# Expert choices in six parts between attention steps, with first steps inside the routing front, zeroes on another queue and rings of four in the expert blocks

## What was changed

- The zero fill of the sorted list is issued from ScalarE's queue behind the front instead of SyncE's.
- Steps 0 to 3 are called from the front's loops, behind batches 8, 10, 12 and 14, on all engines.
- `route` is cut into six parts, called behind VectorE's work of steps 4 to 9; the two matmuls that count (`counts`) come at the ends of steps 7 and 8, one bank each time, and the gate weights are divided in the last part.
- The scatter begins at step 9 instead of 3; the expert stage, which is placed relative to it, comes at step 33 instead of 27, and the combining batches follow it (the last one in steps 71 to 73 of 76).
- The rings of expert weights and of block rows have four places instead of three, and a block's rows are loaded three blocks ahead instead of two. Some semaphores are shared between batches.

```diff
-NX = 3
+NX = 4
...
-SC_FROM = 3
+EARLY = {8: 0, 10: 1, 12: 2, 14: 3}
+ROUTE_AT = {LAG["mx"] + k: k for k in range(6)}
+PX_AT = (LAG["mx"] + 3, LAG["mx"] + 4)
+SC_FROM = LAG["mx"] + 5
 SC_TILES = 3
 FFN_AT = SC_FROM + -(-NT // SC_TILES) + 2
 MOE_AT = tuple(FFN_AT + 1 + (b * 5) // 2 for b in range(NB))
...
 # sync: expert blocks
-                for j in range(NX):
+                for j in range(NX - 1):
                     block_in(j)
                 for j in range(NBLK):
-                    if j >= 1 and j + NX - 1 < NBLK:
+                    if j + NX - 1 < NBLK:
                         block_in(j + NX - 1)
...
-            attn_in(0)
-            sp.wait_ge(s["zt"], 1)
-            for k in range(ZDMAS):
-                sp.dma_start(xs_zero[k, :, :], zt[:, :]).then_inc(ld["zero"], 16)
...
 # every engine: the front's loop over b calls step(EARLY[b]), and then
-            for u in range(STEPS):
+            for u in range(len(EARLY), STEPS):
...
 # tensor
-            def counts():
+            def counts(k):
+                misc_wait(PX_AT[k], "p")
+                if k == 0:
+                    pe.wait_ge(s["sel"], 1)
+                which = (C_ONES, C_BEFORE)[k]
+                pe.matmul(misc, cst[:, which:which + P], sel[:, :, :].rearrange("p t e -> p (t e)"), start=True, stop=True)\
                     .then_inc(s["px_ps"], 1)
...
                 step(u)
+                for k in range(2):
+                    if u == PX_AT[k]:
+                        counts(k)
...
 # scalar, behind the front
+            act.wait_ge(s["zt"], 1)
+            for k in range(ZDMAS):
+                act.dma_start(xs_zero[k, :, :], zt[:, :]).then_inc(ld["zero"], 16)
...
 # vector: the chain's operations as before, under route(part), part 0 to 5
-            route()
+            def route(part):
+                if part == 0:
...
                 step(u)
+                if u in ROUTE_AT:
+                    route(ROUTE_AT[u])
```

More of the change, by code:

```diff
@@ L90 @@
 ROW_DMAS = 16 * 2 * TT
-NX = 3
+NX = 4
 NXT = 4
+NSC = 4
+SC_DMAS = 16 * 2 * TT
 PAD = NT // 2
@@ L237, in build @@
         s_x = [sem(f"s_x{i}") for i in range(NB)]
-        s_xw = [sem(f"s_xw{i}") for i in range(NB)]
+        s_xw = [sem(f"s_xw{i}") for i in range(NXT)]
         s_xa = [sem(f"s_xa{i}") for i in range(2)]
-        s_sc = [sem(f"s_sc{i}") for i in range(NB)]
+        s_sc = [sem(f"s_sc{i}") for i in range(NSC)]
         names = ("const_b", "later", "wcdT_ps", "wcdT", "fold_ps", "fold", "wst0", "wst", "wsth", "wstl", "wgv", "whh", "whl",
@@ L273, in misc_freed @@
         def misc_freed(u, slot):
-            order = ("m", "q", "pvT", "x")
+            order = ("m", "q", "pvT", "x", "p")
             k = u * len(order) + order.index(slot)
@@ L279, in misc_freed @@
                 pu, slot_ = k // len(order), order[k % len(order)]
+                if slot_ == "p":
+                    if pu in PX_AT:
+                        return [(s["pxr"], PX_AT.index(pu) + 1)]
+                    continue
                 what = XSLOT.get(pu % NJ) if slot_ == "x" else slot_
@@ L309, in _ @@
                         .then_inc(ld["ones"], 16)
[L310 to L314, removed]
             def attn_in(b):
-                sp.wait_ge(s_xw[b], 16)
+                sp.wait_ge(s_xw[b % NXT], 16 * (b // NXT + 1))
                 if b >= 2:
@@ L335, in block_in @@
                     sp.dma_start(xg[:, j % NX, :], xs_blk[j, :, :]).then_inc(s_xg[j % NX], 16)
-                for b in range(NB):
-                    sp.wait_ge(s_sc[b], 16 * 2 * TT)
-                    sp.wait_ge(s_xw[b], 16)
-                for j in range(NX):
+                for k in range(NSC):
+                    sp.wait_ge(s_sc[k], SC_DMAS * (NB // NSC))
+                for k in range(NXT):
+                    sp.wait_ge(s_xw[k], 16 * (NB // NXT))
+                for j in range(NX - 1):
                     block_in(j)
                 for j in range(NBLK):
-                    if j >= 1 and j + NX - 1 < NBLK:
+                    if j + NX - 1 < NBLK:
                         block_in(j + NX - 1)
@@ L346, in experts, with step @@
                     sp.dma_start(xs_blk[j, :, :], yo[:, j % 2, :, :].rearrange("p c d -> p (c d)")).then_inc(s_ys[j % 2], 16)
-            for u in range(STEPS):
-                if u == FFN_AT:
-                    experts()
+            def step(u):
                 b = at(u, "xa")
-                if b is not None and b >= 1:
+                if b is not None:
                     attn_in(b)
@@ L382, in _ @@
                         sp.dma_start(out_v[b, :, :, :], rows(b)).then_inc(s_out, 16)
+            for b in range(NB):
+                sp.wait_ge(s["xh"], b + 1)
+                sp.wait_ge(s["xl"], b + 1)
+                sp.dma_start(xhl[b, :, :, :].rearrange("r p t -> p r t"), xt[:, b % NXT, :, :].bitcast(F32))\
+                    .then_inc(s_xw[b % NXT], 16)
+                if b in EARLY:
+                    step(EARLY[b])
+            for u in range(len(EARLY), STEPS):
+                if u == FFN_AT:
+                    experts()
+                step(u)
             sp.wait_ge(s_out, 16 * NB)
@@ L584, in extra @@
                     if what == "kv":
+                        if b == 0:
+                            pe.wait_ge(s["wstl"], 1)
                         pe.wait_ge(s_xa[b % 2], 16 * (b // 2 + 1))
@@ L615, in step @@
                 pv(1)
-            for u in range(STEPS):
+            for b in range(NB + 2):
+                if b < NB:
+                    turn_x(b)
+                if b >= 2:
+                    logits(b - 2)
+                if b in EARLY:
+                    step(EARLY[b])
+            pe.wait_ge(s["const_b"], 2)
+            pe.wait_ge(s["v"], 1)
+            for u in range(len(EARLY), STEPS):
                 if u == FFN_AT:
                     experts(u)
-                if u == LAG["mx"]:
-                    counts()
                 step(u)
+                for k in range(2):
+                    if u == PX_AT[k]:
+                        counts(k)
         @block.scalar
@@ L639, in _ @@
             copy(whl[:, 0:RC], wgv[:, :]).then_inc(s["whh"], 1)
[L641 to L658, removed]
             def experts():
@@ L727, in step @@
                 if b is not None:
+                    act.wait_ge(s["gate"], 1)
                     act.wait_ge(s_gy[b % 3], 16 * 2 * TT * (b // 3 + 1))
@@ L734, in step @@
                     t.then_inc(s["m0"], 1)
-            for u in range(STEPS):
+            for b in range(NB):
+                act.wait_ge(s["xT_ps"], b + 1)
+                if b >= NXT:
+                    act.wait_ge(s_xw[b % NXT], 16 * (b // NXT))
+                    act.wait_ge(s["lg_ps"], b - NXT + 1)
+                copy(xt[:, b % NXT, 0, :], ps[:, PS_XT + b % 3, :]).then_inc(s["xh"], 1)
+                if b >= 2:
+                    act.wait_ge(s["xl"], b - 1)
+                copy(xc[:, b % 2, :], ps[:, PS_XT + b % 3, :]).then_inc(s["xc"], 1)
+                if b == 3:
+                    act.wait_ge(s["wst"], 1)
+                    copy(wsth[:, :, :], wst[:, :, :]).then_inc(s["wsth"], 1)
+                if b in EARLY:
+                    step(EARLY[b])
+            for k in range(NT * 2 * RC // T):
+                act.wait_ge(s["lg_ps"], (k + 1) * T // (2 * RC) // TT)
+                copy(lv[:, k * T // (2 * RC):(k + 1) * T // (2 * RC), :, :].rearrange("p t r c -> p (t r c)"), ps[:, PS_LG + k, :])\
+                    .then_inc(s["lv"], 1)
+            act.wait_ge(s["zt"], 1)
+            for k in range(ZDMAS):
+                act.dma_start(xs_zero[k, :, :], zt[:, :]).then_inc(ld["zero"], 16)
+            for u in range(len(EARLY), STEPS):
                 if u == FFN_AT:
@@ L739, in _ @@
                 step(u)
+                if ROUTE_AT.get(u) == 0:
+                    act.wait_ge(s["lt"], 1)
+                    act.activation(wr[:, :, :], wr[:, :, :], ACT.Exp).then_inc(s["rexp"], 1)
         @block.vector
@@ L787, in _ @@
                     normalise(b - 1)
[L789 to L833, removed]
-                then(dve.tensor_copy(held(0), ps[:, PS_PX + 1, :].rearrange("p (t e) -> p e t", e=E)))
-                for k in range(6):
-                    then(dve.tensor_tensor(held((k + 1) % 2), held(k % 2), held(k % 2, 1 << k), ALU.add))
-                total = cnt[:, 0, :, PAD + NT - 1:PAD + NT]
-                blocks, ends, start = (tb8[:, i, :] for i in range(3))
-                full = tb128[:, :].rearrange("p (e m) -> p e m", e=E)
-                then(dve.tensor_tensor(full, total.to_broadcast([P, E, NFULL]), over(cst[:, C_EDGE:C_EDGE + NFULL], 1, E), ALU.is_gt))
-                then(dve.tensor_reduce(blocks, full, AX_X, ALU.add))
-                sums = tb64[:, :].rearrange("p (e m) -> p e m", e=E)
-                then(dve.tensor_tensor(sums, cst[:, C_UPTO:C_UPTO + E * E].rearrange("p (e m) -> p e m", e=E),
```

(153 more changed lines are left out.)

10 lines of the change are left out of this document (5 added, 5 removed).

## The computation

```python
xn = layernorm(x)                                   # x: (16, 512, 128)
# attention: 16 heads of 8, one key and value head for all
latent = xn @ Wc_down                               # 128 -> 64
q = latent @ Wq_up                                  # 64 -> 16 heads x 8
k, v = split(latent @ Wkv_up)                       # 64 -> 8 + 8
att = softmax(causal(q @ k.T / sqrt(8)))
a = (att @ v) @ Wc_proj
# experts: 8, the best 2 for each row
w = softmax(xn @ Wg + bg)
top_w, top_idx = top_k(w, 2)
top_w = top_w / (top_w.sum() + 1e-8)
f = sum over the 2 chosen e: top_w[e] * (gelu(xn @ W1[e] + b1[e]) @ W2[e] + b2[e])   # 128 -> 512 -> 128
out = x + a + (layernorm(f) * gamma + beta)
```

## Where the time went without the edit

| what | before |
|---|---|
| median of 3 runs | 1198.75 us (1196.36 to 1202.86) |
| the profiled execution's own time | 1204.65 us |
| its span | 1202.9 us |
| TensorE busy (matmul) | 1087.5 us, 90% |
| VectorE busy | 711.0 us, 59% |
| ScalarE busy | 647.9 us, 54% |
| GpSimd busy | 517.9 us, 43% |
| TensorE busy, VectorE busy, 60 to 90 us | 8.5 us, 25.6 us |
| TensorE busy, VectorE busy, 110 to 130 us | 19.8 us, 16.1 us |
| TensorE busy, VectorE busy, 400 to 500 us | 93.9 us, 17.3 us |
| last VectorE addition of attention | 1199.45 us |

### Profiler output for the unedited kernel

The page is one execution under the profiler, slowest core; times in us unless marked ns, Lnnn a source line. Parts: engine busy times, 40 slices in busy tenths (PEclk is TensorE's granted clock), DMA queues, the critical chain, the costliest instruction groups (busy, mean ns, idle before and its releaser), DMA issues.

```text
span 1202.9 us, 22006 instructions
## 1 busy us (share of the span) xinstructions
PE 1087.5 (90%) x7147; PEld 704.4 (59%) x7147; DVE 711.0 (59%) x2962; ACT 647.9 (54%) x1274; POOL 517.9 (43%) x520
## 2 busy tenths in 40 slices
PE   4928999999979999999999999999998998999987
PEld 4914656666646666666666655555554655655554
DVE  7788777777731111111111577778786777778781
ACT  3403776666643333333233576676765666676655
POOL 8818676576411011011010153555545554556460
PEclk9987999999989999999999999899998999999999
DMA  8591121121133343344343411111111111111010
GB/s 241 214 371 49 58 75 51 53 75 53 42 102 124 137 150 128 133 150 137 124 149 121 139 30 38 52 29 55 36 43 52 34 48 35 47 52 36 20 29 19
DMA packets 68673, 106.22 MB, mean 88 GB/s; under 512 B 10881, under 2 KB 37953, under 8 KB 68561
## 3 DMA queue, kind: packets, MB, share of 16 engines
q1 hardware_dynamic: 54752, 64.95, 16.6%
q0 software_dynamic: 13808, 39.88, 10.0%
HBM read 59.14 MB, written 41.42 MB: 84 GB/s over the span
## 4 chain that ended last, share of the span: by engine, by line
PE 67%; DMA 10%; DVE 9%; POOL 4%; issue 4%; SPq 3%; ACT 3%; POOLq 0%; ACTq 0%; DVEq 0%
PE ps L507 14%; PE ps L469 12%; PE ps L548 11%; PE ps L523 11%; DMA xg<-xs 9%; PE ps L537 4%; POOL gy L1057 2%; PE ps L449 2%; DVE yo L879 2%; PE ps L575 2%; PE ps L390 2%; DVE mix L958 1%; PE ps L392 1%; PE ps L391 1%; ACT mix L732 1%
## 5 line engine op out<-in xcount | busy, mean ns | idle before, releaser
L906 DVE CUSTOM_DVE_ANT_0 masked<-later,ps 128x128 bf16<-128x128 f32 (+3 forms) x1024 | 445.9, 483 | 131.1 <-PE ps L507 125.4
L682 ACT ACTIVATE pp<-ps 128x512 f32<-128x512 f32 (+1 forms) x704 | 371.4, 559 | 227.1 <-PE ps L537 223.6
L507 PE MATMUL ps<-kpad,qs 128*128 128x512 f32 (+1 forms) x704 | 315.8, 452 | 52.9 <-DVE nm L906 27.9
L523 PE MATMUL ps<-qs,kpad 128*128 128x512 f32 (+3 forms) x1024 | 278.4, 324 | 0.1
L507 PEld LDWEIGHTS ps<-kpad,qs 128*128 128x128 f32 x704 | 136.9, 195 | 196.9 <-issue 87.6
L668 ACT ACTIVATE hb<-ps,wt 128x512 f32<-128x512 f32 x156 | 107.1, 687 | 200.7 <-PE ps L459 196.0
L523 PEld LDWEIGHTS ps<-qs,kpad 128*128 128x128 f32 x1024 | 185.7, 192 | 15.6 <-ACT pp L682 2.4
L548 PE MATMUL ps<-pp,vv 128*32 128x512 f32 (+3 forms) x2048 | 193.6, 451 | 1.0 <-ACT pp L682 1.0
L537 PE MATMUL ps<-causal_t,ident_b 128*128 128x128 bf16 (+2 forms) x704 | 158.3, 255 | 0.0
L1041 POOL DMA_INDIRECT wt<-in_wpk_dram,widx x39 | 36.4, 934 | 278.5 <-DVE yo L879 277.7
L1034 POOL DMA_INDIRECT xs<-xr,slots x128 | 123.5, 965 | 57.4 <-issue 32.0
(11 more groups left out here) (124 smaller groups left out, 1058.8 us busy)
## 6 DMA issues: line engine op xcount, KB each, us to landing
xs<-zt SPq DMA_DIRECT2D x13, 768.0 KB, 10.9
xg<-xs SPq DMA_DIRECT2D x39, 256.0 KB, 2.8
xs<-yo SPq DMA_DIRECT2D x39, 256.0 KB, 2.0
xr<-in_L_attn_x_dram SPq DMA_DIRECT2D x32, 256.0 KB, 5.3
xhl<-xt SPq DMA_DIRECT2D x16, 512.0 KB, 2.9
xa<-xhl SPq DMA_DIRECT2D x16, 512.0 KB, 3.7
qs<-ms SPq DMA_DIRECT2D x512, 2.0 KB
out_dram<-xr SPq DMA_DIRECT2D x16, 256.0 KB, 2.3
```

The costliest lines, as they stand in the source:

```text
L507: pe.matmul(o, qs[:, n_mx % 4, bass.ts(i, P)], kpad[:, kb, g0:g0 + gn, 0:cols], start=True, stop=True, skip_group_check=True).then_inc(s[" ...
L523: pe.matmul(o[:, h, :], kpad[:, kb, g0 + h, bass.ts(i, P)], qs[:, n_ex % 4, i * P:T], start=(h == 0), stop=False, skip_group_check=True)
L682: act.activation(pp_tile(i)[:, g0:g0 + gn, :], ps[:, PS_EX + w % RING, 0:gn * cols].rearrange("p (g c) -> p g c", g=gn), ACT.Exp, scale=SC ...
L906: r = dve.tensor_tensor_reduce(out=masked[:, w % RING, part], in0=later[:, T - cols:T], in1=ps[:, PS_MX + w % RING, part], scale=-1.0, sca ...
```

## Forecast, written ahead of the run

The six steps carrying the chain were taken to run at VectorE's pace, not TensorE's. Terms 4 + 17 + 9 - 30 us summed to no resolvable change: 1198 us, range 1182 to 1212 us.

## On the chip

New time over old: 1.0061, so slower.

| what | before | after |
|---|---|---|
| median of 15 runs | 1200.03 us (1196.36 to 1205.47) | 1208.15 us (1202.48 to 1213.89) |
| ratio, 95% interval | | 1.0061 (1.0043 to 1.0078) |
| the profiled execution's own time | 1204.65 us | 1203.39 us |
| its span | 1202.9 us | 1201.3 us |
| TensorE busy | 1087.5 us, 90% | 1074.4 us, 89% |

The change made the kernel slower by 0.6%, about 8 us. The traces are therefore read for where large amounts moved, and the runs for the sum.

The account below looks back on a forecast made before the run.

Parts of the forecast that it names:

- front: Start through step 9: chain in parts still runs at VectorE's pace, six steps end near 147 us against 152; 4 us won.
- expert blocks: Expert blocks, 240 to 640 us: ring of four removes TensorE's short load waits, 17 us won; the first, long wait stays.
- fewer batches inside the steps: Attention steps after the expert stage: three combining batches no longer hold up a following step; about 9 us won.
- tail: Behind the last y: closing of batch 14, all of batch 15 and the store, 35 us and more against 7; 30 us lost.
- The case that the prediction held against itself: Whole kernel: front wins nothing as VectorE's parts stretch steps, tail costs 36 us; 1212 us; slower by over 0.5% given 0.32.

## Looking back

### Why the prediction was wrong in its sum, and where it was right

The prediction was 1198 us, no change that can be resolved, as a sum of four terms: front 4 us won, expert blocks 17 us won, fewer batches inside the steps 9 us won, tail 30 us lost. Measured were 1208.15 against 1200.03 us. The outcome has one main cause on the losing side: with the expert stage moved from step 27 to 33, the closing of batch 14 and all of batch 15 run behind the end of attention. With the combining batches set closer together, so that they are back inside the steps, and nothing else moved, the changed kernel took 0.9821 of the kernel before instead of 1.0061, 29 us less. The second loss is the front, 15.5 us by the trace, and together the two eat what the expert blocks win, 36.5 us by the trace.

**The tail was right.** The sum of statistics, closing, gather, mixing, closing and store gave 35 us behind the last y (attention's last division on VectorE), against 7 before. The trace shows 35.7 us, and with the batches set closer together it was 6.1 us.

**The front is the step that failed.** It was to be won by 4 us: row maxima of attention starting near 63 us, six steps with the chain's parts between them (steps 4 to 9) ended near 147 us, against 152 in the old order. The six steps took what was counted, 85.1 us (78.61 to 163.72) against 84. What failed is the start: calling the first four steps from the front was to cost it some 4 us, and the row maxima started at 78.6 us, 15.6 us behind the estimate. The old order ended step 9 at 150.2 us, so 13.5 us were lost there, and 15.5 us at step 10, behind the last part of the chain. Three readings belong to this.

- GpSimd works through the front in order. Put behind a step that waits for projections from TensorE and ScalarE, it delivers the deviations of the next batch 8 us late, twice, and VectorE's normalising and then TensorE stand. With GpSimd's part of the early steps called two batches later, and nothing else moved, VectorE's waits for the deviations fell from 16.3 to 3.8 us, the row maxima started at 66.6 us, the front ended 12.0 us earlier and the kernel took 13 us less. This is the main cause of the front's loss. The Trainium skill says the same of such queues ("PSUM — Partial Sum Buffer", section "Engine vs sequencer instructions"): "ScalarE/VectorE/GpSimdE queues are strict FIFO." The trace agrees, with waits of 7.64 and 6.36 us ahead of work that was ready.
- ScalarE issued the zero fill for 15.3 us right ahead of the query copies of step 4, and VectorE stood 5.5 us before step 5. The prediction took the queue for free. With the fill put on SyncE's queue step 5 ended 4.4 us earlier, but then TensorE waited 8.9 us for row transfers behind the zeroes. The runs took 4.7 us less; the traces do not show where. The Trainium skill states under "DMA: Bandwidth & Descriptors", section "Issuing engines are not separate DMA queues", that starting DMAs on several engines at once saves only the sequencers' time for starting them, which is usually small beside the DMA. The trace agrees for one DMA, about 1.2 us of issue and 9.3 us to its landing (median); but 13 in a row hold the queue for 15 us on either engine, and what that costs hangs on what stands behind it.
- That the chain in parts is not hidden was right. Six steps took 58.7 us in the old order (91.57 to 150.22) and 85.1 us with the chain between them, 26.5 us more (5.5 of them the wait behind the fill) for a chain that took 32.7 us by itself. Even with GpSimd's gaps down to 3.8 us step 10 came at 165.2 us, against 161.3 us before. With the two choices of experts done three times, 14.5 us of VectorE work more made step 9 end 22.7 us later. But the figure of 84 us came out partly by luck: it counted 80 us of VectorE work, and VectorE was busy for 67.1 of the 85.3 us; the rest it stood, mostly waiting for TensorE. The prediction says nothing of TensorE's granted clock: it was 0.89 from 130 to 160 us, where TensorE stood for 8.4 us, and the old order had 1.00 and no pause there. From 90 to 100 us, behind the long pause, the old order had 0.50, and so has the new one. What the clock costs the front was not measured apart.

**The blocks were right in mechanism and mis-sized.** 17 us were counted, the sum of the short waits for block loads. A block became 0.68 us shorter, 28.6 us over all in the trace, and with the ring of four alone the kernel before went down to 0.9783, 26 us. The wait as the profile lists it, 0.5 us a block, is less than what the late load costs: it counts from the end of the matmuls ahead, and where the rows are there in time the next block's transposes start 0.16 us ahead of that end. The long wait of 7.9 us ahead of the blocks also went, which was not predicted. It stays with the ring alone (9.4 us), so another part of the change took it; the later place of the stage is the likely one. By the traces SyncE issued a batch's four key transfers, 3.1 us, just ahead of the first block loads before (from 336.75 us), and in the step ahead of the stage it has none now; that this alone is the reason was not tried.

**The 9 us for fewer batches in the steps are not shown.** By the prediction's own figures, 2.45 us idle and 2.5 us of VectorE's work for each of three batches, it would have been 15 us; no reason is given for 9. The steps not counted elsewhere took 9.4 us less in the trace of the changed kernel. But with all batches back in the steps the last y came only 0.9 us later, and two executions of the same steps behind the blocks, in the kernel before and in the kernel before with the ring of four alone, differ by 6 us as well. A second pair of traces, on two chips, has 5.6 us for the batches. So the price is between nothing and 6 us.

So the errors were 19.5 us too good on the front, 19.5 us too little on the blocks, and some 3 to 9 us too good on the middle. That the first two cancel is luck, and it is why the sum came within 10 us of the measurement. The traces cannot close the book to better than that: the two profiled executions differ by 1.6 us the other way. The case that the prediction held against itself, a front that wins nothing and a tail of 36 us, was put at 1212 us and adds up to 1208 by its own terms; that this is the measured time is luck too, as the front lost 15.5 us and the blocks won twice what it counts.

### What to carry to other kernels

Work that is cut up and set between the steps of a pipeline is hidden only if its engine has time to spare there; add up that engine's work over just those steps, and do not take its idle time for free: here VectorE stood for 18 of 85 us, in waits for TensorE, which waited for VectorE in turn (11.4 us from 94 to 168 us), and added work showed in whole. Look also at who waits behind it in program order on every engine that joins, the issuing queues included. When a stage is shifted, follow its last piece to the end: with six steps of delay, 36 us won in the middle were spent on a tail of 29 us and a slower front. A load that is waited for in every round can be worth more than its listed waits (0.68 us a block for 0.5 us listed here), and deepening the ring by one, tried alone, gave 26 us.

### What the runs showed of the hardware

Pauses of TensorE show in its granted clock: when VectorE's chain made it wait longer, the clock over the same steps fell from 0.87 to 0.77, the same 343 records of TensorE took 63.59 instead of 59.30 us, and the delay (22.7 us) was larger than the added work (14.5 us). And 13 DMA issues of 768 KB each held the issuing queue for 15.3 us on ScalarE and 14.7 us on SyncE.
